# Attention over a shared latent: one value operand for all heads, the heads' value products moved behind the attention

## What was changed

The normed latents themselves, transposed to key tiles of 128 x 64 with a column of ones beside them (`cK`), are now the value operand of all heads. The per-tile value products and their evictions are gone; the latents of each group are transposed back on TensorE (`latents_back`). The attention's output of a pair of heads, 128 rows after the transposing DMA, is multiplied by the pair's block-diagonal value weights (`wv_b`, `value_pair`) and copied back over `woL` by VectorE (`value_out`): from period 3 on, one pair in every second period, the last one behind the first gate of the last stage. The query's halves are issued at key tiles 3 and 7 instead of 4 and 9, the pair's product at key tile 11. ScalarE normalises five row tiles instead of three, and issues them one tile ahead. The last group's two projections are cut into halves between the first score groups; the first four score groups share one buffer. The weights of the last stage are loaded two tiles in three periods instead of all at once.

```diff
+NG0 = 4
+PAIR_AT = tuple(range(3, 2 * NH, 2))
...
 NLN = 4
-ACT_NORM = (6, 10, 14)
-X_USES = []
-for _rt in range(RT_F):
-    if _rt >= GR and _rt % GR == 1:
-        X_USES.append(("R", _rt // GR - 1))
-    if _rt == GR + 3:
-        X_USES += [("M", 0), ("M", 1)]
-    if _rt >= 2 * GR:
-        X_USES += [("V", _rt - 2 * GR, half) for half in (0, 1)]
-X_USES += [("V", RT_F - 2 * GR + i, half) for i in range(GR) for half in (0, 1)]
-X_USES.append(("R", RT_F // GR - 1))
-N_XA = len(X_USES)
-X_USES += [("V", RT_F - GR + i, half) for i in range(GR) for half in (0, 1)]
+ACT_NORM = (6, 7, 10, 11, 14)
+X_USES = [("R", 0), ("M", 0), ("M", 1), ("R", 1), ("C", 0), ("R", 2), ("C", 1)]
 X_AT = {use: k for k, use in enumerate(X_USES)}
+N_X = len(X_USES)
...
         kmem = Stretch(nc, qmem.at, SB_HI)
-        b0 = kmem.at
+        wv_b = kmem.take("wv_b", [128, NH * 64])
+        b1 = kmem.at
         cT = kmem.take("cT", [128, SEQ])
-        Vsb = [kmem.take(f"V{rt}", [128, 1040]) for rt in range(RT_F)]
+        cK = kmem.take("cK", [128, RT_F * 65])
+        kmem.take("spare", [128, 14500])
...
+        def buf(e):
+            return 0 if e < NG0 else (e + 1) % NS
...
             pl.dma_start(out=sink_b[:, :], in_=sink_d[:, :]).then_inc(d_rope, 16)
-            pl.dma_start(out=wkvbv_b[:, :], in_=wkvbv_d[:, :]).then_inc(d_wkvbv, 16)
...
-            for rt in range(RT_F):
-                pl.memset(Vsb[rt][:, :].rearrange("p (h c) -> p h c", c=65)[:, :, 64:65],
-                          1.0).then_inc(p_V1, 1)
+            pl.memset(cK3[:, :, 64:65], 1.0).then_inc(p_V1, 1)
+            pl.memset(wv_b[:, :], 0.0).then_inc(p_V1, 1)
+            pl.wait_ge(p_V1, 2)
...
             pl.wait_ge(t_PB, RT_F // GR)
+            for ph in range(2):
+                pl.dma_start(
+                    out=wv_b[ph * 64:(ph + 1) * 64, :].rearrange("p (a c) -> p a c", c=128)[
+                        :, :, ph * 64:(ph + 1) * 64],
+                    in_=wkvbv_d.rearrange("p (a b c) -> p b a c", b=2, c=64)[:, ph, :, :]).then_inc(d_wv, 16)
...
+                pl.wait_ge(t_O, 1 + 3 * t // 2)
...
-            def project_a(g):
+            def project_a(g, tiles=range(RT_F)):
...
                     te.wait_ge(v_ct, g)
-                for t in range(RT_F):
+                for t in tiles:
...
                                    stop=(t == RT_F - 1), skip_group_check=True)
-                mm.then_inc(t_PA, 1)
-            def project_b(g):
-                for t in range(RT_F):
+                    if t == RT_F - 1:
+                        mm.then_inc(t_PA, 1)
+            def project_b(g, tiles=range(RT_F)):
+                for t in tiles:
...
                                    stop=(t == RT_F - 1), skip_group_check=True)
-                mm.then_inc(t_PB, 1)
+                    if t == RT_F - 1:
+                        mm.then_inc(t_PB, 1)
             def wait_x(k):
-                if 2 <= k < N_XA + 2:
+                if k >= 2:
                     te.wait_ge(x_X, k - 1)
-                elif k >= N_XA + 2:
-                    te.wait_ge(v_VL, k - 1 - N_XA)
-            def squares(g):
-                k = X_AT["R", g]
+            def squares(g, ps):
...
                 te.wait_ge(a_sq, g + 1)
-                wait_x(k)
-                te.matmul(psX[k % 2][:, :], blk_f[:, :], sq[:, :], start=True,
-                          stop=True).then_inc(t_X, 1)
-            def values(rt):
-                if rt == 0:
-                    te.wait_ge(d_wkvbv, 16)
-                te.wait_ge(v_ct, rt // GR + 1)
-                for half in range(2):
-                    k = X_AT["V", rt, half]
-                    wait_x(k)
-                    te.matmul(psX[k % 2][:, :], cT[0:64, rt * 128:(rt + 1) * 128],
-                              wkvbv_b[:, half * 512:(half + 1) * 512], start=True,
-                              stop=True).then_inc(t_X, 1)
+                te.matmul(ps[:, :], blk_f[:, :], sq[:, :], start=True, stop=True).then_inc(t_X, 1)
+            def latents_back(g, ps):
+                te.wait_ge(v_ct, g + 1)
+                for j in range(GR):
+                    rt = g * GR + j
+                    mm = te.matmul(ps[:, j * 64:(j + 1) * 64], cT[0:64, rt * 128:(rt + 1) * 128],
+                                   ident_b[0:64, 0:64], start=True, stop=True)
+                mm.then_inc(t_X, 1)
...
-            def first_query(h):
-                te.matmul(psP[h][:, 0:512], wqbaug_b[:, h * 192:h * 192 + 128], rqT[:, 0:512],
+            def first_query(h, ps_a, ps_b):
+                te.matmul(ps_a, wqbaug_b[:, h * 192:h * 192 + 128], rqT[:, 0:512],
                           start=True, stop=True).then_inc(t_Qa, 1)
-                te.matmul(psP[h][:, 512:1024], wqbaug_b[:, h * 192 + 128:h * 192 + 256], rqT[:, 0:512],
+                te.matmul(ps_b, wqbaug_b[:, h * 192 + 128:h * 192 + 256], rqT[:, 0:512],
...
                 g = rt // GR - 1
-                if g >= 0 and rt % GR == 0:
+                if g == 2 and rt % GR == 0:
+                    transposes(rt)
                     project_a(g)
-                transposes(rt)
-                if g >= 0 and rt % GR == 0:
+                elif g >= 0 and rt % GR == 0:
+                    project_a(g)
+                    transposes(rt)
                     project_b(g)
+                else:
+                    transposes(rt)
                 if g >= 0 and rt % GR == 1:
-                    squares(g)
+                    wait_x(X_AT["R", g])
+                    squares(g, psX[X_AT["R", g] % 2])
...
                     merge_qk(1)
-                if rt >= 2 * GR:
-                    values(rt - 2 * GR)
-            values(RT_F - 2 * GR)
-            values(RT_F - 2 * GR + 1)
+                if g >= 1 and rt % GR == 2:
+                    wait_x(X_AT["C", g - 1])
+                    latents_back(g - 1, psX[X_AT["C", g - 1] % 2])
+                if g == 2 and rt % GR == 2:
+                    project_b(g)
             te.wait_ge(a_slab, 2 * RT_F)
-            te.wait_ge(x_X, X_AT["M", 1] + 1)
+            te.wait_ge(x_X, N_X)
...
             te.wait_ge(p_one, 3)
-            first_query(0)
-            first_query(1)
-            project_a(RT_F // GR - 1)
-            values(RT_F - 2 * GR + 2)
-            project_b(RT_F // GR - 1)
-            values(RT_F - 2 * GR + 3)
+            first_query(0, psP[0][:, 0:512], psP[0][:, 512:1024])
+            latents_back(2, psX[1])
+            first_query(1, psP[1][:, 512:1024], psX[0][:, :])
...
                                rqT[:, c * 512:(c + 1) * 512], start=True, stop=True)
+                if i == 2:
+                    mm._wait_ge(v_cK, 2)
...
+            def value_pair(pi, ps, queries):
+                c, p = divmod(pi, NH // 2)
+                if pi == 0:
+                    te.wait_ge(d_wv, 32)
+                te.wait_ge(d_ob[pi % NOB], 16 * (pi // NOB + 1))
+                te.wait_ge(v_qx, queries)
+                if pi == NH - 2:
+                    te.wait_ge(v_ob, 2 * NH - 1)
+                te.matmul(ps, wv_b[:, p * 128:(p + 1) * 128], woL[p][:, c * 512:(c + 1) * 512],
+                          start=True, stop=True).then_inc(t_V, 1)
...
                         te.wait_ge(v_qx, i + 1)
-                    mm = te.matmul(psS[e % NS][:, j * 512:(j + 1) * 512],
+                    mm = te.matmul(psS[buf(e)][:, j * 512:(j + 1) * 512],
...
-                    if j == 0 and e >= NS:
+                    if j == 0 and 1 <= e < NG0:
+                        mm._wait_ge(a_exp, e)
+                    elif j == 0 and e > NG0:
...
                     i, kt = divmod(u, RT_F)
-                    h = i % NH
...
                         if i == 0:
-                            te.wait_ge(v_VL, 2 * GR)
+                            te.wait_ge(v_qx, 2)
+                            te.wait_ge(x_X, N_X)
+                            te.wait_ge(v_cK, 1)
+                            te.wait_ge(p_V1, 1)
...
+                            if i - 1 in PAIR_AT:
+                                te.wait_ge(v_V, PAIR_AT.index(i - 1) + 1)
...
                             te.wait_ge(v_ob, i - 1)
+                    if i == 0 and kt == 3 * GR:
+                        te.wait_ge(v_cK, 2)
...
                                        eS[e % NE][:, j * 512 + t * 128:j * 512 + (t + 1) * 128],
-                                       Vsb[kt][:, h * 65:(h + 1) * 65], start=(kt == 0 and t == 0),
+                                       cK[:, kt * 65:(kt + 1) * 65], start=(kt == 0 and t == 0),
...
                         mm.then_inc(t_O, 1)
-                    if kt == 4 and i + 2 < 2 * NH:
+                    if kt == (3 if i >= 1 else 6) and i + 2 < 2 * NH:
                         query_a(i + 2)
-                    if kt == 9 and i + 2 < 2 * NH:
+                    if kt == (7 if i >= 1 else 11) and i + 2 < 2 * NH:
...
-            te.wait_ge(v_qx, 2)
+                    if kt == 11 and i in PAIR_AT:
```

(159 more changed lines are left out.)

## The program it belongs to

```python
def attention(h):                       # h: layer norm of x, (4, 2048, 2048); 16 heads
    q = rms_norm(h @ wq_a) @ wq_b       # rank 64; per head 64 plain + 64 rotary
    ckv = h @ wkv_a
    latent, k_pe = ckv[..., :64], ckv[..., 64:]
    kv = rms_norm(latent) @ wkv_b       # per head: 64 plain key, 64 value columns
    k_nope, value = split(kv)
    scores = concat(q_nope, rope(q_pe)) @ concat(k_nope, rope(k_pe)).T * 128 ** -0.5
    return concat_heads(softmax(scores) @ value) @ wo

x = x + layernorm(attention(layernorm(x)))
x = x + layernorm(ffn(layernorm(x)))    # x @ W.T + b, plus the two best of 8 LoRA experts
```

## Where the time went without the edit

| what | value |
|---|---|
| median of 3 runs | 592.46 us (591.67 to 593.69) |
| the profiled execution's own time | 590.92 us |
| span of its slowest core, the one in the profile | 589.4 us |
| TensorE busy | 485.5 us (82%) |
| VectorE busy | 318.0 us (54%) |
| ScalarE busy | 331.1 us (56%) |
| chain that ended last | ScalarE 42%, TensorE 41%, DMA 6%, VectorE 6% |
| granted clock of TensorE, 60 to 90 us and 200 to 366 us | 0.73 and 1.00 of full speed |

### One profiled run, no edit

One profiled execution on the slowest core, in us unless ns is written; L12 is line 12 of the kernel. 1 busy time (PEld: TensorE's weight loads), 2 busy tenths in 40 slices (PEclk: granted clock), 3 DMA queues, 4 the chain that ended last, 5 costly groups with the idle time before them and its releaser, 6 DMA issues.

```text
span 589.4 us, 10335 instructions; the slowest of 8 cores (581.0 to 589.4 us)
## 1 busy us (share of the span) xinstructions
PE 485.5 (82%) x4032; PEld 258.0 (44%) x4032; DVE 318.0 (54%) x574; ACT 331.1 (56%) x362; POOL 23.9 (4%) x58
## 2 busy tenths in 40 slices
PE   0345859597999999999999998948999999999974
PEld 0222534232555555555555555423444444444431
DVE  3738983254444444444444442483768557676643
ACT  1326574836999999999999999110202102112022
POOL 3230000015000000000000000000000000000000
PEclk9999687777999999999999999979999999999988
DMA  8997710009999980000000004521323341123111
GB/s 254 253 248 264 222 64 1 1 1 143 166 180 180 171 142 10 11 11 10 11 10 11 11 10 152 187 73 37 118 61 144 96 118 73 36 79 100 38 71 71
DMA packets 35168, 56.57 MB, mean 96 GB/s; under 512 B 26800, under 2 KB 26800, under 8 KB 31024
## 3 DMA queue, kind: packets, MB, share of 16 engines
q1 hardware_dynamic: 30688, 39.86, 22.3%
q0 software_dynamic: 4432, 16.06, 16.4%
HBM read 57.29 MB, written 8.39 MB: 111 GB/s over the span
## 4 chain that ended last, share of the span: by engine, by line
ACT 42%; PE 41%; DMA 6%; DVE 6%; issue 3%; DVEq 0%; SPq 0%; ACTq 0%
ACT eS L790 38%; PE psF L636 18%; PE psW L613 8%; DMA xtmp<-x_full 6%; PE psA L443 3%; PE psP L429 2%; PE psX L478 2%; PE psB L450 2%; DVE st L868 1%; PE psF L649 1%; PE psF L646 1%; ACT slab L708 1%; PE psW L627 1%; ACT lnb L719 1%; PE psS L552 1%
## 5 line engine op out<-in xcount | busy, mean ns | idle before, releaser
L790 ACT ACTIVATE eS<-psS 128x1536 bf16<-128x1536 f32 x171 | 230.5, 1517 | 6.2 <-PE psS L552 6.1
L552 PE MATMUL psS<-QX,cT 128*128 128x512 bf16 x512 | 141.8, 386 | 15.0 <-ACT eS L790 14.8
L636 PE MATMUL psF<-Wt,lnT 128*128 128x512 bf16 x512 | 118.0, 386 | 3.8 <-DVE xr L1082 3.8
L575 PEld LDWEIGHTS psO<-V,eS 128*128 128x128 bf16 x2048 | 88.8, 98 | 45.5 <-issue 1.6
L575 PE MATMUL psO<-V,eS 128*128 128x65 bf16 x2048 | 96.4, 193 | 0.8 <-ACT eS L790 0.8
L636 PEld LDWEIGHTS psF<-Wt,lnT 128*128 128x128 bf16 x512 | 50.5, 99 | 65.1 <-issue 8.0
L429 PE MATMUL psP<-ident_b,lnb 128*128 128x128 bf16 x256 | 24.3, 271 | 46.3 <-DVE lnb L883 34.2
L552 PEld LDWEIGHTS psS<-QX,cT 128*128 128x128 bf16 x512 | 37.8, 98 | 54.8 <-ACT eS L790 28.9
L613 PE MATMUL psW<-wo_b,woL 128*128 128x512 bf16 x224 | 49.5, 379 | 4.0 <-ACT a_sb L820 3.9
L868 DVE BATCH_NORM_STATS2 st<-xtmp 128x6 f32<-128x512 f32 x64 | 39.5, 679 | 21.1 <-DMA xtmp<-x_full 21.1
L927 DVE CAST QX<-psO 64x512 bf16<-64x512 f32 x30 | 20.5, 683 | 55.2 <-PE psO L535 55.2
(11 more groups left out here) (111 smaller groups left out, 400.0 us busy)
## 6 DMA issues: line engine op xcount, KB each, us to landing
xtmp<-x_full SPq DMA_DIRECT2D x16, 1024.0 KB, 11.7
Wt<-wt POOLq DMA_DIRECT2D x16, 512.0 KB, 52.9
xr<-x_full SPq DMA_DIRECT2D x8, 1024.0 KB, 6.1
out<-xr SPq DMA_DIRECT2D x7, 1024.0 KB, 3.9
wo_b<-wo POOLq DMA_DIRECT2D x1, 4096.0 KB, 31.0
wqkva_b<-wqkva POOLq DMA_DIRECT2D x1, 1024.0 KB, 15.6
out<-xr SPq DMA_DIRECT2D x4, 256.0 KB, 2.2
agw_b<-agw POOLq DMA_DIRECT2D x1, 544.0 KB, 74.8
```

Of the source, the lines that this page charges most:

```text
L552: mm = te.matmul(psS[e % NS][:, j * 512:(j + 1) * 512], cT[:, kt * 128:(kt + 1) * 128], QX[i % 3][:, :], start=True, stop=True)
L575: mm = te.matmul(psO[i % 2][:, t * 65:(t + 1) * 65], eS[e % NE][:, j * 512 + t * 128:j * 512 + (t + 1) * 128], Vsb[kt][:, h * 65:(h + 1) * ...
L636: te.matmul(psF[:, c * 512:(c + 1) * 512], lnT2[q % 2][:, t * 128:(t + 1) * 128], Wt_sb[t][:, c * 512:(c + 1) * 512], start=(t == 0), stop ...
L790: ac.activation(eS[e % NE][:, 0:n], psS[e % NS][:, 0:n], AF.Exp, scale=SCALE).then_inc(a_exp, 1)._wait_ge(t_S, e + 1)
```

## Timing with the edit

Faster: a run takes 1.6% less time than it did.

The changed kernel takes 582.94 us against 592.07 us for the kernel before beside it (median of 4 runs each); the ratio is 0.984, 95% interval 0.981 to 0.987. The slowest core's span went from 589.4 to 580.7 us.

The account below looks back on a forecast made before the run. Bound by TensorE-ScalarE tile hand-over up to about 148 us, then by ScalarE's exponentials alone. Start about 18 us earlier, less about 2 us of gaps and 0.7 us behind: net about 16 us less, 576.5 us, range 567 to 584.

Parts of the forecast that it names:

- two of its terms: Start of the unbroken exponentials on ScalarE, about 18 us earlier; gaps in the exponentials during attention, about 2 us in all.
- The stage ahead of the attention: First stage, 70 to 150 us: value products (14.0%) and evictions (3.9%) leave the chain, 14.3 us together.
- The norms that ScalarE takes over and issues one tile ahead: First stage, 70 to 150 us: normalisations on ScalarE, now issued one tile ahead, hold 5.1% of the chain, 4.1 us.
- The cut projections: Before attention: halved last projections (4.93, 3.56 us) bring first exponentials earlier; score buffer, latents' transposes, last keys' wait offset that.
- The attention stage: Exponentials during attention: about 2 us of gaps in all, from closer query halves waiting for VectorE and one more product.
- the worst case: Attention: 46 query halves and pair products each open a 0.45 us ScalarE gap; 21 us lost, about 595 us; slower 0.05.
- Behind the attention: After the last exponentials: the last pair's product adds an estimated 0.7 us.

## Review

### Why the prediction was right, and where two of its terms were wrong

The kernel became faster, as forecast, but by 9.1 us (592.07 to 582.94) and not by 16, and the time stands at the upper end of the range (582.9 of 584). The main cause of the gain is that the exponentials of the attention stage begin earlier, 25.5 us on the slowest cores, mostly because the value products and their evictions left the stage ahead; 15.3 us of it were lost again in gaps between the exponentials, 8.2 of them at one late DMA. About 18 us and 2 us had been forecast for the two. The direction and its reason were right; that the sum landed in its range is luck in part, because these two terms missed in opposite directions.

*The stage ahead of the attention.* The step was: the value products and their evictions hold 14.3 us of the chain that ended last between 70 and 150 us, and leave it. This held. The kernel before with the value products alone taken out starts its seventh exponential 14.9 us earlier (130.9 against 145.7 us, medians of the eight cores), and takes 578.2 us in place of 593.8 (ratio 0.974). The norms that ScalarE takes over and issues one tile ahead were put at 4.1 us by the same chain; with the norms alone as before, the changed kernel's seventh exponential is 5.4 us later.

*The cut projections.* The step was that what the first exponentials gain by coming between the halves is taken back by the single score buffer, the latents' transposes and the last keys' wait, nothing in sum. This was too low: with the projections whole the seventh exponential of the changed kernel comes 4.4 us later. The three parts, 14.9, 5.4 and 4.4 us, make 24.7 us, near the 23.7 us by which the whole change brings it forward (145.7 to 122.0; on the two slowest cores 25.5). About 18 us had been forecast. One thing no run separates: TensorE's granted clock was mostly higher in the changed kernel too, 0.98, 0.83 and 1.00 of full speed in the three stretches of 10 us from 90 to 120 us, against 0.66, 0.85 and 0.67 in the kernel before (slowest cores; the stretches hold different work). What part of each of the three numbers came through the clock stays open.

*The attention stage.* The step that failed by far: about 2 us of gaps were forecast, from query halves that are closer together and from the pair's product, with VectorE as the only engine to wait for. Between the seventh exponential's start and the last one's, the kernel before has 2.1 us above 1.333 us a piece, the changed kernel 17.4 us (starts read from the trace, on the slowest cores). The 15.3 us more come apart as follows:

- 2.8 us remain without any pair product, and by their pattern they are the query halves at key tiles 3 and 7: in the changed kernel with the pair products left out, 4.9 us are left above the steady pace, against 2.1 before. Two exponentials in 16 come 0.2 to 0.3 us late; in the kernel before, one in 16 came 0.24 us late. The second halves wait for VectorE 8.3 us in all, 19 times, against 3.2 us, 10 times. This part of the forecast held; putting the halves back at 4 and 9 was not run.
- 4.3 us are the pair products and their wait for the query: in the changed kernel with the output weights loaded in eight parts, on the two cores where no pause came, 9.1 us are left, 4.3 above those 4.9. The longest gap, 0.65 us, comes where the product waits 0.48 to 0.59 us for the query ahead of it.
- 8.2 us, what is left, are one pause and the two longer steps behind it, the largest part of the loss. The first pair's product needs the pair's rows through the transposing DMA. That DMA took 18.6 us, and TensorE stood 7.1 us before the product, with the next scores behind it; ScalarE ran out of scores for 7.9 us. With the load of 4 MB cut into eight parts and nothing else but the loads moved, the same transfer lands in 5.6 to 6.7 us, the pause goes on all eight cores, and the kernel takes 577.8 us (its ratio to the kernel before is 0.973 in place of 0.984, some 6 us less), though a smaller pause comes later on five of the cores.

The forecast had also put a price on the worst case: 46 query halves and pair products, each opening a gap of 0.45 us. The attention stage runs 60 halves and 15 products, and most opened no gap; the regular gaps were 0.65 us once in 32 exponentials and 0.2 to 0.3 us five times.

The DMA was slow because it shared the DMA engines with that load and the weight tiles behind it. Packets by queue in the changed kernel, 130 to 152 us (packets, MB, share of 16 engines), and the times to landing:

```profile
q0 software_dynamic: 931, 3.72, 99.9%
q1 hardware_dynamic: 544, 0.13, 5.2%
...
woL<-Ob SPq DMA_TRANSPOSE x1, 18.6
```

Between 160 and 175 us a single weight tile of 512 KB is loaded; its packets end by about 168 us, and the transfer issued at 170.2 us lands in 2.7 us:

```profile
q0 software_dynamic: 217, 0.76, 29.6%
q1 hardware_dynamic: 1088, 0.26, 9.5%
...
woL<-Ob SPq DMA_TRANSPOSE x1, 2.7
```

Each transfer has 544 packets of the queue q1 (two transfers fall into the second stretch). In the first stretch, 931 packets of the loads on q0 held all 16 engines for 99.9% of 22 us, 0.38 us for a packet; while both moved, the trace has as many packets of one queue as of the other, about 80 each in 2 us. By an estimate from these numbers, 34 packets on each of 16 engines, each behind one of 0.38 us, are 13 us; in the trace the transfer's first packet starts 4.3 us after the issue and its last one 14.1 us later, which makes 18.3 of the 18.6 us. The Trainium skill, "DMA: Bandwidth & Descriptors", section "Queues, rings and completion order", says that an engine takes turns between queue rows packet by packet; the trace agrees in its counts (80 and 80 in 2 us): the transfer did not wait for the load's end, it paid about one large packet for each of its small ones.

The trace of the kernel before held the warning. Times to landing of the same 16 transfers there, from the view of the tile `woL`:

```profile
DMA to landing us min/median/max: 2.4/3.3/17.8
```

The first four transfers took 17.1 to 17.8 us there too, and cost nothing, because nobody read `woL` until 371 us. The change moved a reader to 1.7 periods, 11.8 us, behind the transfer's issue. With the load in parts, transfers up to 12.1 us delayed nothing, one of 13.2 us cost a wait of 1.1 us and one of 16.3 us a wait of 4.2. The prediction priced the new product and its copy, and did not ask what the product's operand waits for.

*Behind the attention.* 0.7 us were forecast for the last pair's product; from the last exponential's start to the end of the span the slowest core needs 221.7 us instead of 220.1, 1.6 us more. In the median of the eight cores it is 220.8 instead of 220.2, and the changed kernel's cores lie between 218.3 and 221.7, so this difference is not resolved and neither bears out the 0.7 us nor speaks against it.

On the slowest cores the account closes: 25.5 us earlier, 15.3 and 1.6 us given back, 8.6 us from span to span.

### What to carry to other kernels

When a change makes an engine read, in its middle, what so far was read at the end, look up how long the transfer that fills it takes at its slowest, not at its median, and what else is loading then; here one late operand of TensorE became a pause of ScalarE, which bounded the stage. The shares of the chain that ended last were a good price for the work that left (14.3 us forecast, 14.9 measured), a rougher one for work that was only moved (4.1 and 5.4 us for the norms). And a small difference in time can hide a larger one: with the projections whole the start was 4.4 us later and the time only 1 to 2 us longer, in part because the wait for the first transfer shrank from 7.1 to 4.7 us.

### What the runs showed of the hardware

A VectorE normalisation of 128x2048 (f32 to bf16) stood still while GpSimd filled 16 tiles of 128x1040 one after the other: 12.55 us against 1.35. It did not get through between two fills, one of which started every 0.91 us; it ended 1.1 us after the last fill of all (1.83 us long), though the statistics took 2.47 us beside the same fills, as they do without them. The same normalisation took 9.9 to 13.0 us on the eight cores, and ended 1.1 us after the last fill on each. The Trainium skill, "SBUF — State Buffer", section "SBUF: two separate sides", has the shared port pair as an exclusive lock that one side holds for a whole instruction. The trace agrees in that this instruction ended, on every core, only after the fills had, and adds that a row of fills can keep it out for all of its length.
